# First-half attention: who makes the masked query copies, and what each head's transposes wait for

## The chip, the cores and the metric

The kernel runs on one core of one Trainium2 chip. The metric is the device time of one execution in microseconds (us). Three runs of the kernel before gave 2457.47, 2466.94 and 2467.57 us; the median is 2466.94. The engines are written as in the profile: PE is TensorE (PEld its weight loads), DVE is VectorE, ACT is ScalarE, POOL is GpSimd and SP is SyncE.

## What the kernel computes

The input is 4 batches of 512 tokens with 128 features. The first half is one attention block with a feed-forward network, the second half six layers of windowed attention with feed-forward networks. The change lies in the attention of the first half, which has 16 heads of 8 features and, for each query, four extra "future" keys beside the causal ones:

```python
attn = jnp.einsum('bhtd,bhsd->bhts', q, k) * hs ** (-0.5)
causal_attn = jnp.where(causal_mask, attn, 0.0)
...
sm = jax.nn.softmax(full_attn, axis=-1)
sm_causal = jnp.where(causal_mask, sm[..., :T], 0.0)
...
causal_x = jnp.einsum('bhts,bhsd->bhtd', sm_causal, v)
```

Here B = 4, T = 512, H = 16 and hs = 8. The reference adds the future keys' weighted values to causal_x and projects the result.

## The kernel before

Each half is a row of blocks, one after the other. A block gives each engine its own list of instructions, and the engines meet through semaphores; each list is executed in order. The class Signal wraps a semaphore that rises by a fixed count (`per`) in each round (a batch), so that `at(b, n)` is the value after n events of batch b, and a negative n means an event of the batch before.

The block in question computes the scores, the softmax numerators and the weighted values of all four batches. For a batch it goes through 8 pairs of heads, and for each pair through three units: tiles 0 and 1 of 128 queries together, then tile 2, then tile 3. A unit has 384, 384 and 512 key columns per head. So a batch has 24 units (NU) and 3 units per pair (UP). Below, the three units of a pair are called A, B and C.

The steps of a unit, with the lines of the code before, are these.

- GpSimd makes, once per pair, two masked copies of the batch's queries (qm, L378), one for each head: qT times a column of headcol that is one on that head's 8 feature rows. Before it may overwrite a buffer of qm, it waits for the scores of the pair before the last (L375). Two pairs share one masked product of the values (vm, L372), which waits until the values of the same slot of the batch before are used (L370).
- TensorE computes the scores of both heads (L392), adds the causal mask by a bf16 product (L396), and signals pe_s.
- VectorE takes each row's largest score (rmax, L476) and makes of it and of the largest future score the bias of the exponential (nmax, L480).
- ScalarE computes the exponentials with that bias (probs, L456), with the row sums as a second output. It signals act_exp once per unit, after both heads.
- TensorE transposes the exponentials of both heads into ps_t (L406), 3 or 4 tiles per head. It waits for act_exp and until the transposes before are copied out (L402, L403).
- VectorE copies the transposed tiles to SBUF (pT, L489).
- TensorE multiplies them with vm into the sums ps_n (L420).

TensorE's order in a turn is: scores of unit u, transposes of unit u-1, values of unit u-2. VectorE's is: largest of unit u, then the copy of unit u-1. Scores, probs and pT each have two buffers, chosen by u % 2, while ps_t and ps_n have one. At the end of a batch VectorE adds the bias to the future scores (dfut, L497), ScalarE exponentiates them (efut, L463), and VectorE sums them (L504, L508), all before the next batch's first unit. After a batch's second unit ScalarE copies the value sums of the batch before (pv, L446); the next values wait for that copy. The waits of TensorE that the change touches are these:

```python
def scores(b, u):
    pe.wait_ge(act_exp.handle, act_exp.at(b, u - 1))
    pe.wait_ge(pool_qm.handle, pool_qm.at(b, p + 1))
    ...
def turn(b, u):
    pe.wait_ge(act_exp.handle, act_exp.at(b, u + 1))
    pe.wait_ge(dve_pT.handle, dve_pT.at(b, u))
```

Of the kernel before, what the change touches and what calls it, by code (L numbers as in the profile page):

```python
# [10 lines left out]
ALU = mybir.AluOpType  # L11
ACT = mybir.ActivationFunctionType
# [3 lines left out]
P = 128  # L16
NB, T = 4, 512
NT = T // P
# [5 lines left out]
APAIRS = AH // 2  # L24
# [66 lines left out]
def first_half(nc, d, xT, ident, ident16, mean_w, eps_col, consts_in, consts_ok):  # L91


    with ExitStack() as ctx:
# [3 lines left out]
        def sig(name, per):  # L98
            return Signal(ctx.enter_context(nc.semaphore(name)), per)
# [8 lines left out]
        headcol = sb("a_headcol", [P, AH])  # L108
        rowmask = sb("a_rowmask", [P, 4, P])
# [3 lines left out]
        qT = sb("a_qT", [P, NB * T])  # L113
        kT = sb("a_kT", [P, NB * T])
        v = sb("a_v", [P, NB * T])
# [19 lines left out]
        qm = sb("a_qm", [P, 2, 2, T])  # L135
        vm = sb("a_vm", [P, 4, NT, P])
# [16 lines left out]
        NU, UP = len(units), len(TILES)  # L153

        def heads(p):
            i, jj = p // 2, p % 2
            return [4 * (2 * jj) + i, 4 * (2 * jj + 1) + i]
# [8 lines left out]
        def length(ts):  # L166
            return sum((t + 1) * P for t in ts)
# [8 lines left out]
        pe_vf, act_vf, pe_fl = sig("a_pe_vf", 2), sig("a_act_vf", 2), sig("a_pe_fl", 2)  # L176
        dve_fl, dve_flmax, dve_nfl = sig("a_dve_fl", 2), sig("a_dve_flmax", 2), sig("a_dve_nfl", 2)

        pool_qm, pool_vm = sig("a_pool_qm", APAIRS), sig("a_pool_vm", 4)
        pe_s, dve_rmax, dve_nmax, act_exp = sig("a_pe_s", NU), sig("a_dve_rmax", NU), sig("a_dve_nmax", NU), sig("a_act_exp", NU)  # L180
        pe_t, dve_pT, pe_pv, act_pv = sig("a_pe_t", NU), sig("a_dve_pT", NU), sig("a_pe_pv", NU), sig("a_act_pv", 1)
        dve_dfut, act_efut, dve_fsum, dve_sums = sig("a_dve_dfut", 1), sig("a_act_efut", 1), sig("a_dve_fsum", 1), sig("a_dve_sums", 1)

# [14 lines left out]
        def part(b, size):  # L198

            return slice(b * size, (b + 1) * size) if isinstance(b, int) else bass.ds(b * size, size)  # L200
# [162 lines left out]
        with nc.Block() as block:  # L363
            @block.gpsimd
            def _(pool):
                with pool.Fori(0, NB) as b:
                    for p in range(APAIRS):
                        if p % 2 == 0:
                            i = p // 2
                            pool.wait_ge(pe_pv.handle, pe_pv.at(b, UP * (p + 2) - NU))  # L370
                            pool.sem_inc(pool_seen, 1)
                            nc.gpsimd.tensor_tensor(vm[:, i, :, :], v[:, bass.ds(b * T, T)].rearrange("p (t c) -> p t c", c=P),  # L372
                                                    rowmask[:, i, :].unsqueeze(1).broadcast_to([P, NT, P]), ALU.mult)\
                                .then_inc(pool_vm.handle, 1)
                        pool.wait_ge(pe_s.handle, pe_s.at(b, UP * (p - 1)))  # L375
                        pool.sem_inc(pool_seen, 1)
                        for k, hd in enumerate(heads(p)):
                            ins = nc.gpsimd.tensor_tensor(qm[:, p % 2, k, :], qT[:, bass.ds(b * T, T)],  # L378
                                                          headcol[:, hd:hd + 1].broadcast_to([P, T]), ALU.mult)
                        ins.then_inc(pool_qm.handle, 1)  # L380

            @block.tensor
            def _(pe):
                def scores(b, u):
                    p, ts = units[u]
                    pe.wait_ge(act_exp.handle, act_exp.at(b, u - 1))
                    pe.wait_ge(pool_qm.handle, pool_qm.at(b, p + 1))
                    keys = kT[:, b * T:(b + 1) * T]
                    for t, at, n in spans(ts):
                        for k, hd in enumerate(heads(p)):  # L390
                            rows = slice(32 * (hd // 4), 32 * (hd // 4) + 32)
                            nc.tensor.matmul(ps_s[:, u % 2, k, at:at + n], qm[rows, p % 2, k, t * P:(t + 1) * P],  # L392
                                             keys[rows, 0:n], start=at == 0, stop=False, skip_group_check=True)
                    for k in range(2):
                        for t, at, n in spans(ts):
                            mm = nc.tensor.matmul(ps_s[:, u % 2, k, at + t * P:at + n], ident16[:], cmask[:],  # L396
                                                  start=False, stop=True, skip_group_check=True)
                    mm.then_inc(pe_s.handle, 1)

                def turn(b, u):  # L400
                    p, ts = units[u]
                    pe.wait_ge(act_exp.handle, act_exp.at(b, u + 1))  # L402
                    pe.wait_ge(dve_pT.handle, dve_pT.at(b, u))  # L403
                    for k in range(2):
                        for s in range(length(ts) // P):
                            mm = nc.tensor.transpose(ps_t[:, k, s * P:(s + 1) * P],  # L406
                                                     probs[:, u % 2, k, s * P:(s + 1) * P], ident[:])
                    mm.then_inc(pe_t.handle, 1)

                def values(b, u):  # L410
                    p, ts = units[u]
                    if u == 0:
                        pe.wait_ge(act_pv.handle, act_pv.at(b, 0))
                    pe.wait_ge(pool_vm.handle, pool_vm.at(b, p // 2 + 1 - (0 if u >= 0 else 4)))
                    pe.wait_ge(dve_pT.handle, dve_pT.at(b, u + 1))
                    for t, at, n in spans(ts):
                        for s in range(t + 1):
                            for k, hd in enumerate(heads(p)):
                                i, j = hd % 4, hd // 4
                                mm = nc.tensor.matmul(ps_n[32 * j:32 * j + 32, t * P:(t + 1) * P],  # L420
                                                      vm[:, i, s, 32 * j:32 * j + 32],
                                                      pT[:, u % 2, k, at + s * P:at + (s + 1) * P],
                                                      start=t == 0 and i == 0, stop=False, skip_group_check=True)
                    mm.then_inc(pe_pv.handle, 1)

                def units_of(b, first):
                    for u in range(NU):
                        scores(b, u)
                        if u >= 1 or not first:
                            turn(b, u - 1)  # L430
                        if u >= 2 or not first:
                            values(b, u - 2)

                def rest(b):
                    turn(b, -1)
                    values(b, -2)
                    values(b, -1)

                batches(pe, units_of, rest)

            @block.scalar
            def _(act):
                def keep_values(b):

                    act.wait_ge(pe_pv.handle, pe_pv.at(b, 0))
                    nc.scalar.activation(pv[:, b * T - T:b * T], ps_n, ACT.Copy).then_inc(act_pv.handle, 1)  # L446

                def units_of(b, first):
                    for u, (p, ts) in enumerate(units):
                        if u == 0:  # L450
                            act.wait_ge(dve_sums.handle, dve_sums.at(b, 0))
                        act.wait_ge(dve_nmax.handle, dve_nmax.at(b, u + 1))
                        act.wait_ge(pe_t.handle, pe_t.at(b, u - 1))
                        for k, hd in enumerate(heads(p)):
                            for t, at, n in spans(ts):
                                ins = nc.scalar.activation(probs[:, u % 2, k, at:at + n], ps_s[:, u % 2, k, at:at + n],  # L456
                                                           ACT.Exp, bias=nmax[:, t, hd:hd + 1],
                                                           accum_out=csum[:, t, hd:hd + 1])
                        ins.then_inc(act_exp.handle, 1)
                        if u == 1 and not first:  # L460
                            keep_values(b)
                    act.wait_ge(dve_dfut.handle, dve_dfut.at(b, 1))
                    nc.scalar.activation(efut[:, part(b, FS)], dfut[:], ACT.Exp).then_inc(act_efut.handle, 1)  # L463

                table()
                batches(act, units_of, keep_values)

            @block.vector
            def _(dve):
# [21 lines left out]
                def units_of(b, first):  # L491
# [12 lines left out]
                    nc.vector.tensor_reduce(fsum[:], efut[:, part(b, FS)].rearrange("p (t f h) -> p t h f", f=AF, h=AH),  # L504
                                            AX, ALU.add).then_inc(dve_fsum.handle, 1)
                    dve.wait_ge(dve_fsum.handle, dve_fsum.at(b, 1))
                    dve.wait_ge(act_exp.handle, act_exp.at(b, NU))
                    nc.vector.tensor_tensor(rsum[:, part(b, NT * AH)], fsum[:].rearrange("p t h -> p (t h)"),  # L508
                                            csum[:].rearrange("p t h -> p (t h)"), ALU.add).then_inc(dve_sums.handle, 1)

# [1206 lines left out]
```

## Time and profile before

| | before |
|---|---|
| median of three runs | 2466.94 us |
| the profiled execution | 2467.69 us |
| its span | 2465.9 us |
| the attention block | 106 to 432 us of the span |
| PE, DVE, ACT and POOL busy in that block | 280.7, 240.6, 145.6 and 84.9 us of 326 |
| granted clock of TensorE in that block | 0.96 on average; 0.5 until about 128 us, 0.72 from 272 to 284 us, else 1.0 |

The span runs from the first to the last instruction of the profiled execution. An engine's busy time is the sum of its instructions; issuing, branches and semaphores are not in it. Matmuls are pipelined, so the rows of neighbouring groups overlap a little. A timeline row gives start, duration, engine, line, operation, output and inputs, shape and count. In brackets stands the idle time of that engine before it and what ended that; "issue" is idle time that the profile puts down to no other instruction.

### The profile page before, as it was taken

The page shows a single profiled execution, that of the slowest core. Times are in us where ns is not written, and L with a number is a line of the kernel's source. Part 1 is how long each engine was busy: PE and PEld are TensorE (multiplying, and loading weights), DVE is VectorE, ACT ScalarE, POOL GpSimd, SP SyncE. Part 2 cuts the span into 40 slices and gives each one's busy share as a digit, 9 for nine tenths or more (in the row PEclk, how much of TensorE's full clock was granted, in tenths as well). Part 3 has the DMA queues.
Part 4 walks back from the last instruction along what each step waited for, and adds up shares of the span by engine and source line. Part 5 has one row for each costly group of instructions (what it writes and reads, how often), then busy time and mean ns, then how long its engine had stood idle before and what let it go on. Part 6 is the DMA issues. An engine that isn't in the chain of part 4 may idle for free. (4 is left out here: it accounts for less than half of the span.)

```text
span 2465.9 us, 67624 instructions
## 1 busy us (share of the span) xinstructions
PE 2206.1 (89%) x28656; PEld 1129.7 (46%) x28656; DVE 1363.6 (55%) x1922; ACT 1381.3 (56%) x2392; POOL 1277.9 (52%) x628
## 2 busy tenths in 40 slices
PE   7888888558999999999999999999999999999985
PEld 5555555223454444444444444444444444444433
DVE  2377777524556545665456654566545665456643
ACT  3344444335656666665666656666666665666643
POOL 0122222216765757656576475765757656576530
PEclk9899999778999999999999999999999999999998
DMA  1000000023232213322233231332213322233201
GB/s 43 0 1 1 1 1 1 0 90 73 63 88 61 79 44 71 87 62 73 50 70 88 55 84 44 70 87 62 78 44 70 87 62 72 50 71 70 57 15 35
DMA packets 48632, 133.41 MB, mean 54 GB/s; under 512 B 15268, under 2 KB 18640, under 8 KB 46416
## 3 DMA queue, kind: packets, MB, share of 16 engines
q1 hardware_dynamic: 48336, 129.15, 21.2%
q8 instruction: 224, 3.67, 0.6%
q14 instruction: 72, 0.59, 0.1%
HBM read 26.34 MB, written 2.10 MB: 12 GB/s over the span
## 5 line engine op out<-in xcount | busy, mean ns | idle before, releaser
L886 POOL TENSOR_TENSOR part<-part,rot 128x1024 f32<-128x1024 f32 x192 | 457.0, 2380 | 601.7 <-DMA part<-raw 601.7
L893 POOL TENSOR_TENSOR qk<-part,qk 128x1024 f32<-128x1024 f32 x192 | 457.2, 2381 | 9.6
L1411 DVE TENSOR_TENSOR qk<-ps_a,rot 128x512 f32<-128x512 f32 x384 | 260.5, 679 | 258.8 <-issue 137.7
L985 PE MATMUL ps_b<-wvo,xs 128*32 128x512 f32 x3072 | 398.2, 605 | 4.1 <-ACT wvo L1259 4.1
L1251 ACT ACTIVATE raw<-ps_a 128x512 f32<-128x512 f32 x384 | 226.3, 589 | 203.4 <-PE ps_a L951 201.4
L1273 ACT ACTIVATE vw<-ps_b 128x512 f32<-128x512 f32 x384 | 220.2, 591 | 119.0 <-PE ps_b L985 118.4
L1254 ACT ACTIVATE sqr<-raw 128x512 f32<-128x512 f32 x384 | 242.6, 632 | 36.9 <-ACT raw L1251 2.2
L951 PE MATMUL ps_a<-xs_hi,wqk_hi 128*128 128x512 f32 x384 | 192.2, 500 | 61.9 <-DVE qk L1411 39.7
L1432 DVE TENSOR_TENSOR qk<-qk,ps_o 128x512 f32<-128x512 f32 x144 | 99.1, 688 | 263.5 <-PE ps_o L1003 247.8
L456 ACT ACTIVATE a_probs<-a_bank,a_nmax 128x128 f32<-128x128 f32 (+3 forms) x256 | 132.2, 525 | 178.3 <-DVE a_nmax L480 178.2
L899 POOL TENSOR_TENSOR prob<-prob,sinv 128x1024 f32<-128x1024 f32 x96 | 184.2, 1918 | 79.1 <-DVE sinv L1459 79.1
L1056 PE MATMUL ps_o<-vw,probT 128*32 128x128 f32 x5952 | 195.4, 277 | 19.4 <-ACT probT L1283 10.3
L1056 PEld LDWEIGHTS ps_o<-vw,probT 128*32 128x32 f32 x5952 | 164.8, 111 | 58.6 <-ACT probT L1283 35.9
L1277 ACT ACTIVATE prob<-prob 128x1024 f32<-128x1024 f32 x96 | 101.5, 1058 | 155.6 <-DVE prob L1445 152.7
L378 POOL TENSOR_TENSOR a_qm<-a_qT,a_headcol 128x512 f32<-128x512 f32 x64 | 65.2, 1041 | 220.0 <-PE a_bank L396 220.0
L1023 PEld LDWEIGHTS ps_a<-qk 64*32 64x32 f32 x12288 | 135.6, 106 | 78.5 <-issue 78.5
L1023 PE MATMUL ps_a<-qk 64*32 64x64 f32 x12288 | 167.3, 227 | 0.4 <-issue 0.2
L951 PEld LDWEIGHTS ps_a<-xs_hi,wqk_hi 128*128 128x128 f32 x384 | 73.4, 191 | 179.8 <-issue 91.8
L951 PE MATMUL ps_a<-xs_lo,wqk_hi 128*128 128x512 f32 x384 | 155.0, 404 | 0.0
L951 PE MATMUL ps_a<-xs_hi,wqk_lo 128*128 128x512 f32 x384 | 154.3, 402 | 0.0
L1040 PE MATMUL ps_b<-ident,prob 128*128 128x128 f32 x768 | 108.5, 287 | 45.5 <-POOL prob L899 45.5
L1088 PE MATMUL ps_a<-att,w 128*114 128x512 f32 x288 | 143.9, 624 | 3.0 <-ACT att L1304 3.0
(179 smaller groups left out, 3532.2 us busy)
## 6 DMA issues: line engine op xcount, KB each, us to landing
part<-raw SPq DMA_DIRECT2D x768, 128.0 KB, 2.3
w_load<-in_b_wqk SPq DMA_DIRECT2D x6, 1024.0 KB, 5.1
rot<-in_b_rot SPq DMA_DIRECT2D x6, 1024.0 KB, 4.8
w_load<-in_b_wvT SPq DMA_DIRECT2D x6, 512.0 KB, 3.8
w_load<-in_b_wo SPq DMA_DIRECT2D x6, 512.0 KB, 4.6
w<-in_b_w SPq DMA_DIRECT2D x6, 342.0 KB, 2.9
w<-in_b_w SPq DMA_DIRECT2D x6, 171.0 KB
a_up<-in_x SPq DMA_DIRECT2D x1, 1024.0 KB, 4.9
```

The source lines that it names most:

```text
L886: nc.gpsimd.tensor_tensor(part[:, s, :, :], part[:, s, :, :], rot[:, side, 1:2, :].broadcast_to([P, 2, T]), ALU.mult).then_inc(pool_sin.ha ...
L893: nc.gpsimd.tensor_tensor(qk[:, c:c + 2, WIN:], part[:, s, :, :], qk[:, c:c + 2, WIN:], ALU.add)\
L899: nc.gpsimd.tensor_tensor(rows, rows, sinv[:, g % 2, :].unsqueeze(1).unsqueeze(3) .broadcast_to([P, 2, 16, WIN]), ALU.mult).then_inc(pool_ ...
L951: mm = nc.tensor.matmul(ps_a[:, 1, i % 2, :], w[:, ORDER[i], :], x[:], start=k == 0, stop=k == 2)
L985: mm = nc.tensor.matmul(ps_b[32 * j:32 * j + 32, w % 2, :], xs[:, r % 2, w * WIN:(w + 1) * WIN], wvo[:, j, :, :].rearrange("p g n -> p (g ...
L1023: mm = nc.tensor.matmul(ps_a[32 * w:32 * w + 32, 0, k, (2 * t + a) * 64:(2 * t + a + 1) * 64], qk[half, c, WIN + at:WIN + at + WIN], qk[ha ...
L1056: mm = nc.tensor.matmul(ps_o[32 * w:32 * w + 32, t * P:(t + 1) * P], probT[:, g % 2, n * P + w * WIN:n * P + (w + 1) * WIN], vw[:, win, g ...
L1088: mm = nc.tensor.matmul(ps_a[0:FC, m % 2, a, :], w1[:, a * FM + m, :], xn[:], start=True, stop=True)
L1251: nc.scalar.activation(raw[:, s, i % 2, :], ps_a[:, 1, i % 2, :], ACT.Copy).then_inc(act_raw.handle, 1)
L1254: nc.scalar.activation(sqr[:, i % SQUARES, :], raw[:, s, i % 2, :], ACT.Square).then_inc(act_sqr.handle, 1)
L1273: nc.scalar.activation(vw[:, w, :], ps_b[:, w % 2, :], ACT.Copy).then_inc(act_vw.handle, 1)
L1411: nc.vector.tensor_tensor(qk[:, ORDER[i], WIN:], ps_a[:, 1, i % 2, :], rot[:, side, 0, :], ALU.mult)\
```

## The change

GpSimd no longer makes the masked query copies and keeps only the four value products of a batch. ScalarE makes the query copies, as a Copy whose scale is the head's column of headcol. It does so for the first pair ahead of the first batch, and for each further pair after the exponentials of unit B of the pair before it; the signal is called act_qm. The exponentials signal act_exp after each head, twice per unit. The transposes wait for their own head's exponentials, and first for ps_t to be free. All other users of act_exp count in steps of two.

```diff
             def _(pool):
                 with pool.Fori(0, NB) as b:
-                    for p in range(APAIRS):
...
-                        pool.wait_ge(pe_s.handle, pe_s.at(b, UP * (p - 1)))
                         pool.sem_inc(pool_seen, 1)
-                        for k, hd in enumerate(heads(p)):
-                            ins = nc.gpsimd.tensor_tensor(qm[:, p % 2, k, :], qT[:, bass.ds(b * T, T)],
-                                                          headcol[:, hd:hd + 1].broadcast_to([P, T]), ALU.mult)
-                        ins.then_inc(pool_qm.handle, 1)
+                    for p in range(0, APAIRS, 2):
+                        i = p // 2
+                        pool.wait_ge(pe_pv.handle, pe_pv.at(b, UP * (p + 2) - NU))
...
                 def scores(b, u):
                     p, ts = units[u]
-                    pe.wait_ge(act_exp.handle, act_exp.at(b, u - 1))
-                    pe.wait_ge(pool_qm.handle, pool_qm.at(b, p + 1))
+                    pe.wait_ge(act_exp.handle, act_exp.at(b, 2 * (u - 1)))
+                    pe.wait_ge(act_qm.handle, act_qm.at(b, p + 1))
...
                 def turn(b, u):
                     p, ts = units[u]
-                    pe.wait_ge(act_exp.handle, act_exp.at(b, u + 1))
                     pe.wait_ge(dve_pT.handle, dve_pT.at(b, u))
                     for k in range(2):
+                        pe.wait_ge(act_exp.handle, act_exp.at(b, 2 * u + k + 1))
                         for s in range(length(ts) // P):
...
+                def one_head(b, p):
+                    act.wait_ge(pe_s.handle, pe_s.at(b, UP * (p - 1)))
+                    for k, hd in enumerate(heads(p)):
+                        ins = nc.scalar.activation(qm[:, p % 2, k, :], qT[:, part(b, T)], ACT.Copy,
+                                                   scale=headcol[:, hd:hd + 1])
+                    ins.then_inc(act_qm.handle, 1)
+
                 def units_of(b, first):
+                    if first:
+                        one_head(b, 0)
...
-                        ins.then_inc(act_exp.handle, 1)
+                            ins.then_inc(act_exp.handle, 1)
+                        if u % UP == 1 and p + 1 < APAIRS:
+                            one_head(b, p + 1)
+                        elif u % UP == 1 and b + 1 < NB:
+                            one_head(b + 1, 0)
                         if u == 1 and not first:
                             keep_values(b)
```

## Rows read from the trace of the kernel before

**Rows 1.** The page's first line: the span of the profiled execution.

```profile
span 2465.9 us, 67624 instructions
```

**Rows 2.** Waits, 110 to 428 us: waiting line <- releaser: total us, times, longest.

```profile
POOL a_qm L378 <- PE a_bank L396: 220.0, 30, 10.5
...
PEld a_bank L406 <- ACT a_probs L456: 45.2, 33, 2.3
PE a_bank L406 <- ACT a_probs L456: 33.1, 30, 1.2
```

**Rows 3.** Timeline of one regular pair: start, us, engine, line, operation [idle before].

```profile
154.74 1.09 PE L406 MATMUL a_bank<-ident,a_probs 128*128 128x128 f32 x8 [1.15 <-ACT a_probs L456]
...
160.33 0.28 PE L396 MATMUL a_bank<-a_cmask,ident 128*128 128x128 bf16 x2
...
160.79 2.04 POOL L378 TENSOR_TENSOR a_qm<-a_qT,a_headcol 128x512 f32<-128x512 f32 x2 [6.38 <-PE a_bank L396]
...
161.91 0.94 DVE L480 SCALAR_TENSOR_TENSOR a_nmax<-a_rmax,a_nflmax 128x2 f32<-128x2 f32 x1
...
164.39 1.09 PE L406 MATMUL a_bank<-ident,a_probs 128*128 128x128 f32 x8 [1.15 <-ACT a_probs L456]
```

**Rows 4.** Timeline, the last two pairs of the last batch, without query copies beside them.

```profile
413.42 1.09 PE L406 MATMUL a_bank<-ident,a_probs 128*128 128x128 f32 x8 [1.15 <-ACT a_probs L456]
...
420.58 0.17 DVE L480 SCALAR_TENSOR_TENSOR a_nmax<-a_rmax,a_nflmax 128x2 f32<-128x2 f32 x1
420.65 0.52 PEld L392 LDWEIGHTS a_bank<-a_kT,a_qm 32*128 32x128 f32 x8 [0.20 <-issue]
...
420.78 0.69 ACT L456 ACTIVATE a_probs<-a_bank,a_nmax 128x512 f32<-128x512 f32 x1 [1.97 <-DVE a_nmax L480]
421.37 0.20 ACT L456 ACTIVATION_READ_ACCUMULATOR a_probs<-a_bank,a_nmax 128x1 f32 x1
...
421.51 0.40 PE L396 MATMUL a_bank<-a_cmask,ident 128*128 128x128 bf16 x4
...
422.03 0.20 ACT L456 ACTIVATION_READ_ACCUMULATOR a_probs<-a_bank,a_nmax 128x1 f32 x1
422.28 0.86 PEld L406 LDWEIGHTS a_bank<-ident,a_probs 128*128 128x128 f32 x8 [0.55 <-ACT a_probs L456]
422.29 1.09 PE L406 MATMUL a_bank<-ident,a_probs 128*128 128x128 f32 x8 [0.37 <-ACT a_probs L456]
...
424.71 0.21 ACT L456 ACTIVATION_READ_ACCUMULATOR a_probs<-a_bank,a_nmax 128x1 f32 x1
...
425.06 0.82 PE L406 MATMUL a_bank<-ident,a_probs 128*128 128x128 f32 x6
...
429.65 0.43 DVE L497 TENSOR_TENSOR a_dfut<-a_fl,a_nmax 128x256 f32<-128x256 f32 x1
```

**Rows 5.** Groups by line and shape, 106 to 432 us: busy us, mean ns | idle before.

```profile
L480 DVE SCALAR_TENSOR_TENSOR a_nmax<-a_rmax,a_nflmax 128x2 f32<-128x2 f32 x64 | 34.0, 532 | 2.2
...
L446 ACT ACTIVATE a_pv<-a_bank 128x512 f32<-128x512 f32 x3 | 1.8, 597 | 1.0 <-PE a_bank L420 1.0
...
L204 ACT ACT_TABLE_LOAD x1 | 1.3, 1283 | 8.7 <-PEq L242 8.7
```

**Rows 6.** Timeline around the end of the first batch.

```profile
183.73 1.09 PE L406 MATMUL a_bank<-ident,a_probs 128*128 128x128 f32 x8 [1.21 <-ACT a_probs L456]
...
191.78 1.27 POOL L372 TENSOR_TENSOR a_vm<-a_v,a_rowmask 128x512 f32<-128x512 f32 x1
...
191.87 1.45 DVE L497 TENSOR_TENSOR a_dfut<-a_fl,a_nmax 128x256 f32<-128x256 f32 x1
...
204.87 1.09 PE L406 MATMUL a_bank<-ident,a_probs 128*128 128x128 f32 x8 [1.15 <-ACT a_probs L456]
```

**Rows 7.** Timeline, start of the block.

```profile
106.43 1.28 ACT L204 ACT_TABLE_LOAD   x1 [8.70 <-PEq L242]
...
110.28 1.65 PE L392 MATMUL a_bank<-a_kT,a_qm 32*128 32x128 f32 x8 [5.65 <-POOL a_qm L378]
```

More of the change, by code:

```diff
@@ L177, in first_half @@
         dve_fl, dve_flmax, dve_nfl = sig("a_dve_fl", 2), sig("a_dve_flmax", 2), sig("a_dve_nfl", 2)
-        pool_qm, pool_vm = sig("a_pool_qm", APAIRS), sig("a_pool_vm", 4)
-        pe_s, dve_rmax, dve_nmax, act_exp = sig("a_pe_s", NU), sig("a_dve_rmax", NU), sig("a_dve_nmax", NU), sig("a_act_exp", NU)
+        act_qm, pool_vm = sig("a_act_qm", APAIRS), sig("a_pool_vm", 4)
+        pe_s, dve_rmax, dve_nmax, act_exp = sig("a_pe_s", NU), sig("a_dve_rmax", NU), sig("a_dve_nmax", NU), sig("a_act_exp", 2 * NU)
         pe_t, dve_pT, pe_pv, act_pv = sig("a_pe_t", NU), sig("a_dve_pT", NU), sig("a_pe_pv", NU), sig("a_act_pv", 1)
@@ L366, in _ @@
                 with pool.Fori(0, NB) as b:
-                    for p in range(APAIRS):
[L368 to L374, printed above, removed]
-                        pool.wait_ge(pe_s.handle, pe_s.at(b, UP * (p - 1)))
+                    for p in range(0, APAIRS, 2):
+                        i = p // 2
+                        pool.wait_ge(pe_pv.handle, pe_pv.at(b, UP * (p + 2) - NU))
                         pool.sem_inc(pool_seen, 1)
-                        for k, hd in enumerate(heads(p)):
-                            ins = nc.gpsimd.tensor_tensor(qm[:, p % 2, k, :], qT[:, bass.ds(b * T, T)],
-                                                          headcol[:, hd:hd + 1].broadcast_to([P, T]), ALU.mult)
-                        ins.then_inc(pool_qm.handle, 1)
+                        nc.gpsimd.tensor_tensor(vm[:, i, :, :], v[:, bass.ds(b * T, T)].rearrange("p (t c) -> p t c", c=P),
+                                                rowmask[:, i, :].unsqueeze(1).broadcast_to([P, NT, P]), ALU.mult)\
+                            .then_inc(pool_vm.handle, 1)
             @block.tensor
@@ L506, in units_of @@
                     dve.wait_ge(dve_fsum.handle, dve_fsum.at(b, 1))
-                    dve.wait_ge(act_exp.handle, act_exp.at(b, NU))
+                    dve.wait_ge(act_exp.handle, act_exp.at(b, 2 * NU))
                     nc.vector.tensor_tensor(rsum[:, part(b, NT * AH)], fsum[:].rearrange("p t h -> p (t h)"),
```

## The prediction

> **What bounds the kernel now.** I read the page's head first: the span is 2465.9 us [rows 1], and the profiled execution took 2467.69 us, 0.75 above the median of the runs shown (2466.94), so sums made against the one hold for the other. The chain of waits is of no use here: it follows the last instruction, in the second half, some 2000 us after the edited stage. So I went to that stage, 106 to 432 us, and asked who waits for whom. TensorE is busy nearly throughout. Its repeated wait is that of the transposes (L406) for the exponentials (L456): 33.1 us on the matmul side, 45.2 us on the weight side, about one wait for each of the 32 pairs. GpSimd's masked copies wait for scores 30 times [rows 2]. GpSimd is idle for most of the stage, so its share says nothing; what matters is when it runs.
>
> A timeline of one regular pair shows that. I call its three units A (tiles 0 and 1), B (tile 2) and C (tile 3). A pair takes 9.65 us (154.74 to 164.39). Scores C end at 160.61, and at 160.79 GpSimd starts the two masked copies, which run to 162.83. The subtraction that makes the exponential's bias (L480) starts at 161.91 and ends at 162.85, 0.02 behind GpSimd. The transposes of C then wait 1.15 us at 164.39 [rows 3].
>
> The trace holds its own control, which is the best evidence here: the last two pairs of the last batch, beside which GpSimd has nothing left to copy. There the same subtraction takes 0.17 us instead of 0.94, the wait of the transposes falls from 1.15 to 0.37 (0.55 on the weight side), and the pair takes 422.29 - 413.42 = 8.87 us [rows 4]. So the 0.77 is on the path. All subtractions of this shape, 64 with 34.0 us, agree: n at 0.94 and the rest at 0.17 give n = 30 [rows 5], the number of GpSimd's waits.
>
> **The change part by part.**
>
> *Copies off GpSimd.* Of the 30 delayed subtractions one is in the cold first pair and three close a batch (both counted below); 26 are regular: 26 x 0.77 = 20.0 us. Next late is the 0.37 to 0.55 wait for the exponential.
>
> *Copies onto ScalarE.* Two per pair, of 128x512, with a scale read from a column. The trace has no such form. Nearest below is the plain copy of 128x512, 0.597 [rows 5]; nearest above the exponential of that size with its bias column, 0.69 [rows 4]. I take 0.65, so 1.3 us per pair (1.19 to 1.38). They stand between the exponentials of B and C. ScalarE is idle there for 1.97 us (418.81 to 420.78), and the next pair's scores, which now need them, load weights at 420.65 [rows 4]: room 1.84, spare 0.46 to 0.65. So I cost them at nothing; past 1.84 per pair each microsecond delays scores and exponential C one for one. The wait ahead of them (scores of the pair before) ended a pair earlier, so it holds nothing. Queued behind the copies are exponential C, and after a batch's second unit the copy of the value sums, for which the next values wait.
>
> *Transposes head by head.* In the control the score block ends at 421.51 + 0.40 = 421.91; head 0's exponential ends at 421.57, head 1's at 422.23, and the transposes start at 422.29 [rows 4]. Eight of them take 1.09, so head 0's four fill 0.55: started at about 421.85 they end at 422.40, behind head 1. So the wait goes: 0.37 by the matmul row, 0.55 by the weight row, and I take 0.45. Late next is exponential A, which ends at 424.92 against transposes at 425.06 [rows 4]; these come 0.45 earlier, at 424.61, but head 1's are the second half of 0.82, at 425.02, so 0.1 is spare. With 26 regular pairs and the next to last: 27 x 0.45 = 12.2 us.
>
> *The added waits.* One more wait on TensorE in each of 96 transposes, with head 1's transposes, then values and scores, queued behind it. Bounds: nothing, and the 0.20 idle on the weight side that stands behind two waits (420.65) [rows 4], which no idle on the matmul side answers. I take a quarter of it, 0.05: 96 x 0.05 = 4.8 us lost (0 to 19.2).
>
> *Batch ends.* Two pairs around one take 204.87 - 183.73 = 21.14 us, 1.84 more than two regular ones. The subtraction and the wait are saved twice, 2 x (0.77 + 0.45) = 2.4. The addition for the future part (L497), 1.45 us there beside GpSimd and 0.43 at the end without it [rows 4, 6], could bring 1.0 more; the copy of the value sums, now 1.3 later, could take 1.2 back. I take 2.4 (1.2 to 3.5), times 3: 7.2 us.
>
> *Start and end.* The first scores start at 110.28 on GpSimd's product; ScalarE's table load ends at 107.71 [rows 7], two copies end at 109.0: 1.2 us. The last transposes gain 0.5 with head 0.
>
> **Sum:** 20.0 + 12.2 + 7.2 + 1.2 + 0.5 - 4.8 = 36.3 us; 2467.69 - 36.3 = 2431.4. I forecast 2431 us. Its own range is 2420 (weight-side gain 14.9, batch ends 10.5, no cost of waits: 47.1) to 2440 (matmul-side gain 10.0, batch ends 3.6, waits 0.08 each: 27.6).
>
> **The rivals.**
>
> *The split brings nothing (14%).* Head 1 may be the later anyway, or the second wait may eat the gain. Against it: head 0 ends 0.66 before head 1 [rows 4]. For it: the two queues meet within 0.1 to 0.2. Without the 12.2: 2443.6.
>
> *The split costs its upper bound as well (6%).* Waits at 0.20, another 14.4: 2458, no measurable change.
>
> *The value masks take the stall over (6%).* GpSimd keeps 16 products (four per batch) of 1.27 us [rows 6], 12 of them beside running pairs. They now start on the values of an odd pair's unit C, no longer behind the copies. L497 shows that they delay VectorE too: beside the product of 191.78 to 193.05 it ended at 193.32 and took 1.45, without one 0.43 [rows 4, 6]. I place them behind the subtraction of B and beside copies from PSUM, and scores C end late enough. If each hit a subtraction: 12 x 1.27 = 15, 2446. The Trainium skill, page "SBUF — State Buffer", section "SBUF: two separate sides", states that VectorE and GpSimd share a port pair as an exclusive lock, and that a VectorE operation with two SBUF inputs waits for a whole GpSimd instruction. By that rule, moving two thirds of GpSimd's work does not remove the hazard, it only leaves the order of arrival to decide; the trace agrees for L480 and L497.
>
> *ScalarE becomes the bound: slower (4%).* One mechanism: a table load at each change between copy and exponential, twice per pair at 1.283 [rows 5]. Then 1.3 + 2.57 = 3.87 us stand in 1.84 of room; 2.03 too much, the pair is 9.65 - 1.22 + 2.03 = 10.46, 0.81 over today, and 31 pairs make 25: 2491 with the start's gain. It decides from 1.84 + 1.22 = 3.06 us inserted. Against it: the stage has three such copies among exponentials (L446) and a single load [rows 5]. The Trainium skill, page "ScalarE: Activation LUTs", section "What ACT_TABLE_LOAD costs", puts a switch at 2.66 us with its drain; by that, 6.62 us would be inserted and the time would be about 2580 (an estimate). The same page's section "Table sets: the hidden batching unit" has copy in every set, which that single load bears out.
>
> **How the numbers follow.** Forecast 70%, rivals 14, 6, 6 and 4%. About 0.5% (12 us) is what a measurement of this kernel can tell from no change: faster means under 2454.6, slower over 2479.3. Forecast, lost split and value masks are faster: 90%; the costly split is the same: 6%; the table loads are slower: 4%. The range runs from 2418 to 2449: the sum's two best ends, two microseconds more for the spread of the runs, and up to the value masks' case with a little of the same spread. About 2 in 10 is left out.
>
> **What would show it.** The subtraction's 64 of two columns at 0.17 mean each; GpSimd with 16 products in the stage; ScalarE's 64 copies of 0.60 to 0.69 with one table load; no wait of scores for them; a regular pair at 8.4 to 8.5 us; the transposes' wait for exponentials near zero. A pair at 8.87 or more says that the split failed; 0.9 on a subtraction beside a value mask, that the stall moved; a wait of scores on ScalarE, that the room was too small. The forecast is wrong if the stage shortens by less than 25 us.

## The result and the profile after

| | before | after |
|---|---|---|
| median of the runs | 2467.26 us (4 runs, 2457.47 to 2472.28) | 2426.39 us (4 runs, 2423.17 to 2431.45) |
| the profiled execution | 2467.69 us | 2428.52 us |
| its span | 2465.9 us | 2426.7 us |
| the attention block, table load to last values | 328.3 us | 289.2 us |

The ratio is 0.9838, with a 95% interval of 0.9819 to 0.9858. The forecast was 2431 with a range of 2418 to 2449. The profiled executions differ by 39.2 us, the attention blocks by 39.1, so on balance nothing was gained or lost elsewhere: the part ahead of the block is 1.3 us longer, the part behind it 1.5 shorter.

The head of the page of the changed kernel (span; busy time, share and instructions by engine):

```profile
span 2426.7 us, 67560 instructions
...
PE 2205.4 (91%) x28656; PEld 1126.8 (46%) x28656; DVE 1337.2 (55%) x1922; ACT 1419.7 (59%) x2456; POOL 1213.1 (50%) x564
```

TensorE's busy time has hardly moved (2206.1 us before): the work is the same, and its gaps went.

The block's start in the changed kernel's timeline, to set beside [rows 7]:

```profile
107.77 1.28 ACT L204 ACT_TABLE_LOAD   x1 [10.11 <-PEq L242]
...
110.54 1.65 PE L385 MATMUL a_bank<-a_kT,a_qm 32*128 32x128 f32 x8 [4.58 <-ACT a_qm L444]
```

From table load to first scores it is 2.77 us instead of 3.85. The last row of the block on TensorE, before:

```profile
433.65 1.07 PE L420 MATMUL a_bank<-a_pT,a_vm 128*32 128x128 f32 x16 [0.63 <-DVE a_pT L489]
```

and after:

```profile
395.93 1.07 PE L413 MATMUL a_bank<-a_pT,a_vm 128*32 128x128 f32 x16 [0.70 <-DVE a_pT L495]
```

So the block ends at 434.72 and at 397.00 us, which with the starts at 106.43 and 107.77 makes 328.3 and 289.2.

The waits of the changed kernel in the block (waiting line <- releaser: total us, times, longest), to set beside [rows 2]:

```profile
PEld a_bank L399 <- ACT a_probs L458: 5.8, 31, 0.4
...
PEld a_bank L399 <- DVE a_pT L495: 5.4, 7, 1.7
PE a_bank L385 <- ACT a_qm L444: 4.6, 1, 4.6
PE a_bank L399 <- DVE a_pT L495: 4.1, 7, 1.4
```

The transposes are now at line L399. On the weight side they wait 5.8 us in all for exponentials (45.2 before); on the matmul side 0.5 us of it is left, one wait in the first pair. What else is left on the matmul side is 4.1 us for VectorE, around the batch ends. The scores wait once for ScalarE's copies, at the block's start.

The groups in the block, by line and shape (count | busy us, mean ns | idle before), to set beside [rows 5]:

```profile
L444 ACT ACTIVATE a_qm<-a_qT,a_headcol 128x512 f32<-128x512 f32 x64 | 42.4, 715 | 0.0
...
L486 DVE SCALAR_TENSOR_TENSOR a_nmax<-a_rmax,a_nflmax 128x2 f32<-128x2 f32 x64 | 10.5, 163 | 2.2
...
L204 ACT ACT_TABLE_LOAD x2 | 2.6, 1283 | 10.5 <-PEq L242 10.1 <-PEq L363 0.4
```

The instruction that the prediction calls a subtraction (L480, now L486) multiplies the row's largest score by -1 and takes the smaller of that and a second SBUF tile, nflmax; below it is called the bias instruction. All 64 of this shape take 0.163 now. ScalarE's copies take 0.715 each. Of the two table loads, the second opens the next block; there is none between copies and exponentials.

A regular pair in the changed kernel's timeline, with the columns of [rows 3] and [rows 4]:

```profile
194.23 1.19 PE L399 MATMUL a_bank<-ident,a_probs 128*128 128x128 f32 x8
...
194.52 0.20 ACT L458 ACTIVATION_READ_ACCUMULATOR a_probs<-a_bank,a_nmax 128x1 f32 x1
194.77 0.42 PEld L399 LDWEIGHTS a_bank<-ident,a_probs 128*128 128x128 f32 x4 [0.17 <-ACT a_probs L458]
...
199.62 1.33 ACT L444 ACTIVATE a_qm<-a_qT,a_headcol 128x512 f32<-128x512 f32 x2
...
201.58 0.16 DVE L486 SCALAR_TENSOR_TENSOR a_nmax<-a_rmax,a_nflmax 128x2 f32<-128x2 f32 x1
201.65 0.52 PEld L385 LDWEIGHTS a_bank<-a_kT,a_qm 32*128 32x128 f32 x8 [0.20 <-issue]
...
201.78 0.69 ACT L458 ACTIVATE a_probs<-a_bank,a_nmax 128x512 f32<-128x512 f32 x1 [0.83 <-DVE a_nmax L486]
...
202.51 0.40 PE L389 MATMUL a_bank<-a_cmask,ident 128*128 128x128 bf16 x4
...
202.75 1.19 PE L399 MATMUL a_bank<-ident,a_probs 128*128 128x128 f32 x8
```

The bias instruction of C takes 0.16 us (201.58). ScalarE's two copies run from 199.62 to 200.95, ahead of the next scores' weight load at 201.65. The score block ends at 202.91, and the eight transposes start at 202.75, without a wait. In the same place one pair earlier, head 1's weights wait 0.17 us (194.77) for an exponential that ends at 194.72. A pair takes 202.75 - 194.23 = 8.52 us.

I compare pairs below by the interval between the first scores of one and of the next, read from the timelines. Of the 31 intervals two fall into the cold start, three hold a batch's end, and 26 are regular: 9.64 to 9.71 us before, 8.51 after (8.60 once). The three at a batch's end are 11.49, 13.73 and 11.48 before, 9.94 after. The 13.73 lies in the stretch of lower clock from 272 to 284 us, so 2.25 us of the 39.1 belong to the clock and not to the change.

The two cold intervals went from 11.82 and 10.95 to 11.19 and 10.40. The first lies at a granted clock of 0.5 (1.2 GHz) throughout in both profiles. In the second TensorE is busy from end to end in both, at a mean granted clock of 0.73 before and 0.78 after; a second profile of the changed kernel (the run set beside late sums below), with the clock at 1.0 (2.4 GHz) there, has 8.51. So these 0.55 us belong to the clock too, 2.8 us with the others.

### The profile page after: what moved, and what is told of

The parts are those of the page before. It is cut to its first block and busy times, and to the rows that moved or that the text cites. A ratio compares the mean times of both kernels' runs of the same rounds, so it can differ in the third digit from the quotient of the medians.

```text
span 2426.7 us, 67560 instructions
## 1 busy us (share of the span) xinstructions
PE 2205.4 (91%) x28656; PEld 1126.8 (46%) x28656; DVE 1337.2 (55%) x1922; ACT 1419.7 (59%) x2456; POOL 1213.1 (50%) x564
## 5 line engine op out<-in xcount | busy, mean ns | idle before, releaser
L371 POOL TENSOR_TENSOR a_vm<-a_v,a_rowmask 128x512 f32<-128x512 f32 x16 | 20.2, 1269 | 310.5 <-PE a_bank L413 202.7
L1046 PE MATMUL ps_b<-ident,prob 128*128 128x128 f32 x768 | 106.3, 283 | 45.2 <-POOL prob L905 45.2
```

## The experiments

The first two take the change apart, the next two ask what delayed VectorE, the next two look for what ScalarE's copies and the added waits cost, and the last ones go after what is left. The kernel before took 2463.97 us beside the first four (8 runs), 2468.03 beside the next four (11 runs) and 2467.32 beside the last (9 runs); expected times start from 2467.

**The move without the split.** All transposes of a unit wait for both heads.

```diff
                     for k in range(2):
-                        pe.wait_ge(act_exp.handle, act_exp.at(b, 2 * u + k + 1))
+                        pe.wait_ge(act_exp.handle, act_exp.at(b, 2 * u + 2))
```

> The changed kernel, but the transposes wait for the exponentials of both heads before the first of them: the move of the copies without the split. Theory (two separate terms, the port and the split): as in the control pair of the trace before, a regular pair takes 8.87 us instead of 8.51, the transposes of unit C wait 0.37 us, the bias subtractions stay at 0.17; some 31 pairs x 0.36 = 11 us more than the changed kernel, about 2437. Rival A (the split brings nothing): 8.51 per pair and 2426. Rival B (the move alone brings nothing): 9.65 per pair and 2467.

Measured: 2441.67 us, 22.3 less than the kernel before, ratio 0.9902 (0.9877 to 0.9927); a regular pair takes 8.93 us. Neither rival holds. The timeline of this run around unit C:

```profile
175.87 0.16 DVE L486 SCALAR_TENSOR_TENSOR a_nmax<-a_rmax,a_nflmax 128x2 f32<-128x2 f32 x1
...
177.31 0.20 ACT L458 ACTIVATION_READ_ACCUMULATOR a_probs<-a_bank,a_nmax 128x1 f32 x1
...
177.66 1.06 PE L399 MATMUL a_bank<-ident,a_probs 128*128 128x128 f32 x8 [0.47 <-ACT a_probs L458]
```

The bias instruction is short, yet the transposes still wait 0.47 us, until both exponentials are done. The move alone brings 9.645 - 8.925 = 0.72 per pair. The pair is 0.05 longer than the control of [rows 4]: the exponential ends at 177.51 and the transposes start 0.15 behind it, not 0.06 as there, which more than covers it. The order of the two waits of the transposes differs between the two kernels; whether that is the reason was not tried.

**The split without the move.** The kernel before, with head-by-head signals.

```diff
-                    pe.wait_ge(act_exp.handle, act_exp.at(b, u + 1))
                     pe.wait_ge(dve_pT.handle, dve_pT.at(b, u))
                     for k in range(2):
+                        pe.wait_ge(act_exp.handle, act_exp.at(b, 2 * u + k + 1))
...
-                        ins.then_inc(act_exp.handle, 1)
+                            ins.then_inc(act_exp.handle, 1)
```

> The kernel before with the split alone; GpSimd still makes the masked copies. Theory: the subtraction of unit C stays at 0.94 us; head 0's exponential ends 0.78 after its start, so the transposes start 0.67 earlier and end 0.54 earlier, behind head 1: a regular pair takes 9.65 - 0.54 = 9.11 us, about 2467 - 29 x 0.54 = 2451. Rival A (the split helps only where the bias comes early): 9.65 and 2467. Rival B (the split is the whole gain): 8.51 and 2426.

Measured: 2450.68 us, 13.3 less than the kernel before, ratio 0.9945 (0.9924 to 0.9965); a regular pair takes 9.20 us, 0.44 less than before. The gain fits the 16 us of the theory (29 x 0.54) within its interval, the pair is 0.09 longer than expected, and the rivals fall. Its timeline at unit C of a regular pair:

```profile
156.25 0.28 PE L396 MATMUL a_bank<-a_cmask,ident 128*128 128x128 bf16 x2
...
156.72 2.04 POOL L378 TENSOR_TENSOR a_qm<-a_qT,a_headcol 128x512 f32<-128x512 f32 x2 [5.94 <-PE a_bank L396]
...
157.83 0.94 DVE L480 SCALAR_TENSOR_TENSOR a_nmax<-a_rmax,a_nflmax 128x2 f32<-128x2 f32 x1
...
158.69 0.94 DVE L489 COPY a_pT<-a_bank 128x768 f32<-128x768 f32 x1
...
159.39 0.19 ACT L456 ACTIVATION_READ_ACCUMULATOR a_probs<-a_bank,a_nmax 128x1 f32 x1
...
159.73 1.23 PE L406 MATMUL a_bank<-ident,a_probs 128*128 128x128 f32 x8 [0.57 <-DVE a_pT L489]
```

GpSimd starts 0.19 behind the scores (156.53 to 156.72), much as in [rows 3], and the bias instruction ends at 158.77, 0.01 behind it. What I had missed lies behind that. Head 0's exponential, which I had named as the last event, ends at 159.58, but VectorE's copy of unit B's transposes, queued behind the late bias instruction, only at 159.63; the transposes of C need that buffer and start at 159.73. A late bias instruction delays the exponential behind it and VectorE's own queue alike.

**Unread products on GpSimd.** ScalarE makes the copies that are used; GpSimd makes them as well, at the old time, into a spare buffer. Nothing waits for them but GpSimd's own next write.

```diff
+                        pool.wait_ge(pe_s.handle, pe_s.at(b, UP * (p - 1)))
+                        pool.wait_ge(pool_spare.handle, pool_spare.at(b, p - 1))
                         pool.sem_inc(pool_seen, 1)
...
+                        for k, hd in enumerate(heads(p)):
+                            ins = nc.gpsimd.tensor_tensor(spare[:, p % 2, k, :], qT[:, bass.ds(b * T, T)],
+                                                    headcol[:, hd:hd + 1].broadcast_to([P, T]), ALU.mult)
+                        ins.then_inc(pool_spare.handle, 1)
```

> The changed kernel, with ScalarE's copies in use, while GpSimd makes the old products again at their old time, into a buffer that nobody reads. Theory (VectorE's two-input subtraction waits for a GpSimd instruction that reads and writes SBUF): the subtraction of unit C is back at 0.94 us and ends with GpSimd's products, a regular pair takes about 9.11 us as with the split alone, about 2444. Rival (what counted was which engine the scores wait for, or GpSimd's late result): 0.17, 8.51 and 2426.

Measured: 2448.84 us in a single run; the 64 bias instructions take 33.5 us in all (34.0 before, 10.5 after), a regular pair 9.28 us. The theory holds: work that nobody uses brings the delay back, so what the move removed is GpSimd's presence. Nothing else on the path runs longer than in the changed kernel: ScalarE's exponentials and copies and VectorE's reductions and copies from PSUM keep their mean times within 0.02 us, and only VectorE's addition for the future part goes along, 1.19 us against 0.43. Its timeline, two neighbouring pairs:

```profile
166.85 0.29 PE L399 MATMUL a_bank<-a_cmask,ident 128*128 128x128 bf16 x2
...
167.39 2.04 POOL L381 TENSOR_TENSOR a_spare<-a_qT,a_headcol 128x512 f32<-128x512 f32 x2 [7.24 <-PE a_bank L399]
...
168.43 1.02 DVE L496 SCALAR_TENSOR_TENSOR a_nmax<-a_rmax,a_nflmax 128x2 f32<-128x2 f32 x1
...
170.40 1.24 PE L409 MATMUL a_bank<-ident,a_probs 128*128 128x128 f32 x8 [0.65 <-DVE a_pT L505]
```

and

```profile
176.13 0.28 PE L399 MATMUL a_bank<-a_cmask,ident 128*128 128x128 bf16 x2
...
176.75 2.04 POOL L381 TENSOR_TENSOR a_spare<-a_qT,a_headcol 128x512 f32<-128x512 f32 x2 [6.01 <-PE a_bank L399]
...
177.71 0.17 DVE L496 SCALAR_TENSOR_TENSOR a_nmax<-a_rmax,a_nflmax 128x2 f32<-128x2 f32 x1
...
178.87 1.19 PE L409 MATMUL a_bank<-ident,a_probs 128*128 128x128 f32 x8
```

In the first, the scores end at 167.14 and GpSimd starts at 167.39. By half of its 2.04 us the first product is over at 168.41, just before the bias instruction starts (168.43), and the second one holds it to 169.45, 0.02 behind the end of both. (The pair is 0.17 longer than the 9.11 expected: 0.09 as with the split alone, the rest mostly because GpSimd starts 0.25 behind the scores here.) In the next pair the scores end at 176.41 and GpSimd starts at 176.75, 0.09 later than in the first. Now the bias instruction comes at 177.71, while the first product should run to 177.77, and takes 0.17. The interval is 8.52 us there, and so it is once in each of the first three batches. What counts is the instruction in flight, not GpSimd's whole task.

**Writes alone on GpSimd.** The same place, with two memsets of 128x1024 instead of the products (the edit is shown against the run before).

```diff
-                            ins = nc.gpsimd.tensor_tensor(spare[:, p % 2, k, :], qT[:, bass.ds(b * T, T)],
-                                                    headcol[:, hd:hd + 1].broadcast_to([P, T]), ALU.mult)
+                            ins = nc.gpsimd.memset(spare[:, k, :, :], 0.0)
```

> As the run with unread products, but GpSimd only writes at that time: two memsets of 128x1024 per pair into a buffer that nobody reads, which read nothing. Theory 1 (the delay is a conflict of reads): the subtraction stays at 0.17 and the pair at 8.51, 2426. Theory 2 (any GpSimd instruction holds it): the subtraction ends with the memset that runs beside it, and the pair grows with it. The run tells only if the memsets still run when the subtraction starts, 1.3 us after the scores.

Measured: 2421.86 us in a single run; the bias instructions take 0.164, a regular pair 8.51.

```profile
172.43 1.84 POOL L381 MEMSET a_spare<- 128x1024 f32 x2 [5.37 <-PE a_bank L398]
...
173.48 0.16 DVE L495 SCALAR_TENSOR_TENSOR a_nmax<-a_rmax,a_nflmax 128x2 f32<-128x2 f32 x1
```

The memsets run from 172.43 to 174.27, the bias instruction at 173.48 starts and ends inside them in 0.16 us. So the condition of this run was met, and the first theory holds: these memsets, which read nothing, do not delay the bias instruction. The Trainium skill, page "SBUF — State Buffer", section "SBUF: two separate sides", states that a VectorE operation with two SBUF inputs meets the lock only against a GpSimd operation that reads SBUF; the two runs agree with that.

**Twice the copies on ScalarE**, the unread ones first.

```diff
+                    for k, hd in enumerate(heads(p)):
+                        nc.scalar.activation(spare[:, p % 2, k, :], qT[:, part(b, T)], ACT.Copy,
+                                             scale=headcol[:, hd:hd + 1])
                     for k, hd in enumerate(heads(p)):
                         ins = nc.scalar.activation(qm[:, p % 2, k, :], qT[:, part(b, T)], ACT.Copy,
```

> The changed kernel with four copies per pair on ScalarE instead of two, the two unread ones first. Theory (the copies cost nothing only within the room ahead of the next scores): four take about 2.6 us where 2.0 are free (exponential B ends at 181.2, the scores' weights load at 183.2 in the changed kernel's trace); the scores of the next pair wait about 0.6 us for ScalarE, a regular pair takes about 9.1 us, about 2445. Rival (ScalarE, idle for much of the stage, takes them unseen): 8.51 and 2426.

Measured: 2447.99 us in a single run; a regular pair takes 9.02, 0.51 more than the changed kernel (0.6 was expected). Its timeline:

```profile
173.27 1.33 ACT L445 ACTIVATE a_spare<-a_qT,a_headcol 128x512 f32<-128x512 f32 x2
...
174.50 1.32 ACT L448 ACTIVATE a_qm<-a_qT,a_headcol 128x512 f32<-128x512 f32 x2
...
175.97 0.92 PE L386 MATMUL a_bank<-a_kT,a_qm 32*128 32x128 f32 x8 [0.44 <-ACT a_qm L448]
```

Four copies take 2.55 us (173.27 to 175.82); the scores wait for them on the matmul side and start at 175.97. So the room is real: two copies fit, and four are 0.44 to 0.51 us too many. That puts it at 2.04 to 2.11 us, where the prediction reckoned 1.84. ScalarE's idle share in the block gave no hint of it.

**Twelve more waits per pair on TensorE**, all met already or by the first.

```diff
                     for k in range(2):
-                        pe.wait_ge(act_exp.handle, act_exp.at(b, 2 * u + k + 1))
+                        for again in range(3):
+                            pe.wait_ge(act_exp.handle, act_exp.at(b, 2 * u + k + 1))
```

> The changed kernel with each head's wait in the transposes written three times, 12 more waits of TensorE per pair, all long satisfied or satisfied with the first. Theory (a wait costs TensorE's stream 0.05 us, as estimated in the prediction): a regular pair takes 8.51 + 0.6 = 9.1 us, about 2445. Rival (waits that are met are hidden behind queued matmuls): 8.51 and 2426.

Measured: 2423.83 us in a single run. The first scores of two neighbouring pairs, TensorE's timeline:

```profile
172.40 0.93 PE L385 MATMUL a_bank<-a_kT,a_qm 32*128 32x128 f32 x8
...
180.97 0.92 PE L385 MATMUL a_bank<-a_kT,a_qm 32*128 32x128 f32 x8
```

A regular pair takes 8.57 us, 0.06 more for twelve waits: 0.005 us each. The rival holds but for these 0.06. The twelve repeat waits that stand there already; the wait that the change puts between the heads is not tried by itself.

**Late sums.** VectorE's chain at a batch's end, behind which the next batch's first largest scores stood, moves into the next batch; the row sums get a second buffer.

```diff
-                        if u == 0:
-                            act.wait_ge(dve_sums.handle, dve_sums.at(b, 0))
+                        if u == 0 and b >= 2:
+                            act.wait_ge(dve_sums.handle, dve_sums.at(b - 1, 0))
...
+                def sums(b):
                     dve.wait_ge(act_efut.handle, act_efut.at(b, 1))
...
+                def units_of(b, first):
+                    for u in range(NU):
+                        largest(b, u)
+                        if u >= 1 or not first:
+                            keep_T(b, u - 1)
+                        if u == 3 and not first:
+                            sums(b - 1)
+                        if u == NU - 1:
...
```

What it is to take away stands in the changed kernel's timeline at the end of the first batch:

```profile
184.67 1.09 PE L399 MATMUL a_bank<-ident,a_probs 128*128 128x128 f32 x8 [0.22 <-DVE a_pT L495]
...
188.29 1.21 PE L399 MATMUL a_bank<-ident,a_probs 128*128 128x128 f32 x6 [0.68 <-DVE a_pT L495]
...
192.36 0.58 PEld L413 LDWEIGHTS a_bank<-a_pT,a_vm 128*32 128x32 f32 x12 [0.17 <-ACT a_pv L439]
```

> The changed kernel with VectorE's chain at the end of a batch moved: the addition for the future part comes after the copy of the transposes, the two row sums after the second pair's first copy of the next batch, and the row sums of the exponentials have two buffers. Theory (what is left at a batch's end is that chain): the pair at a batch's end takes 8.6 to 8.8 us instead of 9.94, three of them 3.4 to 4.0 us less, about 2422.5. Rival (the copy of the value sums behind ScalarE's copies, or the next batch's first unit, takes its place): 9.9 and 2426.

> The changed kernel once more, on the same chip as the run with late sums: 2426, the ratio to the kernel before 0.984, a regular pair 8.51 us and a batch's last pair 9.94. With late sums the time should lie 3.4 to 4.0 us below it if the chain is what is left, and equal it if not.

Measured: with late sums 2422.06 us, ratio 0.9815 (0.9790 to 0.9839); the changed kernel once more beside it 2426.25, ratio 0.9828 (0.9797 to 0.9859), with 8.51 and 9.94 as before. The interval at a batch's end is 9.13 with late sums. So three times 0.81 went, not 1.1 to 1.3, and by their times the two kernels can't be told apart. The timeline with late sums shows what came next:

```profile
188.15 0.59 ACT L439 ACTIVATE a_pv<-a_bank 128x512 f32<-128x512 f32 x1
...
188.79 0.85 PE L413 MATMUL a_bank<-a_pT,a_vm 128*32 128x128 f32 x12 [0.54 <-ACT a_pv L439]
```

The values wait 0.54 us for the copy of the value sums, which stands behind ScalarE's masked copies: the rival's wait, in part.

**Late sums, and the value sums copied first.**

```diff
+                        if u == 1 and not first:
+                            keep_values(b)
                         if u % UP == 1 and p + 1 < APAIRS:
                             one_head(b, p + 1)
                         elif u % UP == 1 and b + 1 < NB:
                             one_head(b + 1, 0)
-                        if u == 1 and not first:
-                            keep_values(b)
```

> The kernel with late sums, and after a batch's second unit ScalarE copies the value sums before the two masked copies instead of behind them. In the run with late sums the next values waited 0.54 us for that copy. Theory (that wait is what is left of the batch's end): 9.13 - 0.54 = 8.6 us for the pair at a batch's end, three times 0.54 = 1.6 us less than with late sums, about 2420.5. Rival (the masked copies, now 0.6 us later, come too late for the next scores): 9.1 and 2422.

Measured: 2420.34 us, ratio 0.9807 (0.9791 to 0.9822). The intervals at a batch's end are 8.52, 8.57 and 8.57. The timeline:

```profile
186.19 0.59 ACT L439 ACTIVATE a_pv<-a_bank 128x512 f32<-128x512 f32 x1
...
186.67 1.34 ACT L444 ACTIVATE a_qm<-a_qT,a_headcol 128x512 f32<-128x512 f32 x2
...
187.45 0.85 PE L413 MATMUL a_bank<-a_pT,a_vm 128*32 128x128 f32 x12
```

The copy of the value sums ends at 186.78, the masked copies at 188.01, and neither the values (187.45) nor the next scores wait. A batch's end is now a pair like the others. By the intervals that is 3 x 1.4 = 4.2 us less than the changed kernel. The medians differ by 6, but the intervals of the ratios overlap: this kernel is ahead of the one before beyond doubt, and of the changed one only by its profile, as these two were not run side by side.

## Why the prediction came out, step by step

The forecast gain was 36.3 us; without the 2.8 us of clock the block gained 36.3. The two agree far more closely than their terms do. The wait for a pair's unit C lies in the interval after that pair's own, so the intervals can be set beside the terms, with the 0.15 per pair for the added waits shared out:

| | forecast | measured |
|---|---|---|
| 26 regular intervals | 20.0 + 11.7 - 3.9 = 27.8 | 26 x 1.13 + 0.2 - 0.1 = 29.5 |
| three at a batch's end | 7.2 - 0.5 = 6.7 | 3 x 1.54 = 4.6 |
| start of the block | 1.2 | 1.1 |
| two cold intervals | -0.2 | 0.6, and 0.55 of clock |
| end, from the last pair's scores | 0.5 + 0.5 - 0.2 = 0.8 | 0.4 |

(The 0.2 is three intervals of 9.70 and 9.71 before, the 0.1 the one of 8.60 after; 1.54 is 11.48 - 9.94.)

- **The control pair carried the argument.** The last pairs of [rows 4] had promised 0.77 for an undelayed bias instruction; the move alone gave 0.72, and the unread products took it back. That the bias instruction, and not the copies' own lateness, was on the path is shown by those two runs.
- **The split** gave 8.925 - 8.515 = 0.41 beside the move. With the 0.015 of its three added waits put back that is 0.425, so the term of 0.45 was nearly right; less the waits charged against it I had counted 0.30.
- **The added waits were mis-sized**: 0.05 each, 4.8 us in all, against 0.005 measured on repeated waits, some 0.5 us. I had taken a quarter of an idle time on the weight side that stands behind two waits [rows 4], without a reason to put it down to them. My lower bound, nothing, was the better choice: no idle on the matmul side answered it.
- **The room on ScalarE** was there, a little wider than reckoned: 1.84 against 2.04 to 2.11 by the run with four copies. The single copy, 0.715, lies above my upper bound of 0.69; two take 1.33, inside 1.19 to 1.38. The Trainium skill, page "ScalarE: Activation LUTs", section "What ACT_TABLE_LOAD costs", gives an activation with immediate operands 186 ns and 0.833 ns per element, and 93 ns more for an operand read from a column; for 512 elements that makes 0.706 (an estimate), which the run bears out.
- **The batch ends were counted twice in part.** I saved the bias instruction's delay and the wait twice in the two pairs around an end, but the second of these pairs stands among the 26 regular ones: 3 x 1.22 = 3.7 us too much. What a batch's end itself gave, 1.54, is more than the 1.2 that then remains; the addition for the future part takes 0.43 now instead of 1.45, as in [rows 4], and I had held the later copy of the value sums against that. In the changed kernel that copy holds nothing, where I had feared 1.2: the 0.17 us put down to it on the weight side (192.36) stand there in other units as well, without it (195.35).
- **The first pair's split was left out.** I had counted nothing in the cold pairs. For the late bias instruction that was right: it falls into the second interval, where TensorE had no gap before either. But the transposes of the first pair's unit A waited 1.22 us for the exponentials before (115.59) and wait 0.50 now (115.14), and the first interval gained 0.63. It is 11.18 with the split alone and 11.88 with the move alone, so the gain there is the split's.
- **Rivals.** The split brought something, and its waits cost next to nothing. The value masks took no stall over: no bias instruction takes more than 0.17 us in the changed kernel. (The copies that left were 65 of GpSimd's 85 us, three quarters and not the two thirds of the prediction; nothing in its sum hangs on that.) ScalarE loads no table between copy and exponential.

The waits (4.3 us too dear), the rest of the batch ends and the first pair (1.0 and 0.6 missed) made the forecast too low; the double count (3.7), the bias instruction (26 x 0.05 = 1.3) and the split (27 x 0.03 = 0.8) made it too high. That they cancel is luck, within the range that the bounds had given. The 1.7 us by which the medians (40.9) exceed the profiles (39.2) are within the spread of the runs and stay open.

## What to carry to other kernels

When a small VectorE instruction takes five times its usual time, look at what GpSimd does at that moment, and look in the same trace for a place where GpSimd has nothing to do: that pair prices the move before anything is built. The gain then comes from the timing of one instruction and not from a busy share; neither GpSimd's 85 us nor ScalarE's 146 of 326 said anything about it. Before moving work onto an idle engine, measure the gap between the two instructions it will stand between, since that gap, not the idle share, is the room.

## What the runs showed of the hardware

- A VectorE instruction with two SBUF inputs, 0.17 us alone, ended 0.02 us behind the GpSimd product that was in flight (0.94 to 1.02 us in all), took 0.17 where it came as one of two products ended, and was not delayed by memsets of 0.95 us that only write. The delay stands in its own duration and not in idle time before it.
- A wait on TensorE that is met, written again, cost 0.005 us in the stream of transposes (0.06 us for twelve).
